# A causal mask added by VectorE in PSUM in place of a mask product on TensorE

### What is the reference?

```python
def _L1_attn_ref(x, Wq, bq, Wk, bk, Wv, bv, Wu, bu):
    b, t, e = x.shape                      # 1, 2048, 64
    h = Wq.shape[1] // e                   # 8
    q = (x @ Wq + bq).reshape(b, t, h, e)
    k = (x @ Wk + bk).reshape(b, t, h, e)
    v = (x @ Wv + bv).reshape(b, t, h, e)
    scores = jnp.einsum('bihe,bjhe->bhij', q, k) / jnp.sqrt(jnp.asarray(e, jnp.float32))
    i = jnp.arange(t)[:, None]
    j = jnp.arange(t)[None, :]
    scores = jnp.where(j >= i, -jnp.inf, scores)
    scores = jnp.where(i == 0, 0.0, scores)
    att = jax.nn.softmax(scores, axis=-1)
    att = jnp.where(i == 0, 0.0, att)
    out = jnp.einsum('bhij,bjhe->bihe', att, v).reshape(b, t, h * e)
    return out @ Wu + bu
```

### Which lines change?

The diagonal blocks for the row maximum no longer get the product with the mask. Instead DVE adds the 128x128 mask (bf16, in SBUF) onto the diagonal part of the block in PSUM, in place, waits for that add, and then takes the maximum as before. The mask on the turned scores stays a product.

```diff
@@ scores_max (TensorE)
                 m = pe.matmul(ps[:, g % 3, 0:w], q1[:, h % 2, q0:q0 + P], k1[:, jc * BANK:jc * BANK + w],
-                              start=True, stop=jc < ic)
-                if jc == ic:
-                    m = pe.matmul(ps[:, g % 3, r * P:(r + 1) * P], identb[:, :], mask_q[:, :], start=False, stop=True)
+                              start=True, stop=True)
                 m.then_inc(s_sm, 1)
@@ take_max (VectorE)
                 dve.wait_ge(s_sm, g + 1)
+                if jc == ic:
+
+                    diag = ps[:, g % 3, r * P:(r + 1) * P]
+                    st.did(dve.tensor_tensor(diag, diag, mask_q[:, :], ALU.add))
+                    st.after()
                 dve.tensor_reduce(mx[:, n % 2, r, jc:jc + 1], ps[:, g % 3, 0:w], AX_X, ALU.max).then_inc(s_mxd, 1)
```

### Where does the old version spend its time?

One profiled execution on the slowest core, in us unless ns is written; L12 is line 12 of the kernel. 1 busy time (PEld: TensorE's weight loads), 2 busy tenths in 40 slices (PEclk: granted clock), 3 DMA queues, 4 the chain that ended last, 5 costly groups with the idle time before them and its releaser, 6 DMA issues.

```text
span 1020.4 us, 13214 instructions
## 1 busy us (share of the span) xinstructions
PE 791.8 (78%) x3959; PEld 551.4 (54%) x3960; DVE 680.5 (67%) x1239; ACT 593.7 (58%) x1162; POOL 635.4 (62%) x586
## 2 busy tenths in 40 slices
PE   1648888742449991799999999999999999349993
PEld 1212222222449981476767777677777676245662
DVE  5368999957476645677667676666666762557776
ACT  3546666622514422466776777767767778238882
POOL 7105666610676616278888888989888889405662
PEclk9968999966669975699999999999999999659997
DMA  4600000056010000000000000000000000000000
GB/s 25 137 0 1 0 1 1 1 95 96 19 56 17 12 18 17 1 1 2 0 2 1 1 1 2 1 1 1 1 1 2 1 1 1 0 0 1 1 1 21
DMA packets 32154, 13.74 MB, mean 13 GB/s; under 512 B 27154, under 2 KB 30359, under 8 KB 32090
## 3 DMA queue, kind: packets, MB, share of 16 engines
q1 hardware_dynamic: 30554, 11.29, 5.6%
q0 software_dynamic: 1536, 1.67, 1.4%
HBM read 9.52 MB, written 3.44 MB: 13 GB/s over the span
## 4 chain that ended last, share of the span: by engine, by line
PE 54%; DVE 19%; POOL 13%; ACT 7%; issue 5%; DMA 1%; POOLq 0%; ACTq 0%; DVEq 0%
POOL arena L647 8%; PE ps L1019 6%; PE ps L1045 5%; PE ps L1064 5%; PE ps L1046 5%; PE ps L948 5%; PE ps L1066 5%; ACT late L1268 3%; PE ps L1155 3%; PE ps L1141 3%; PE ps L1076 2%; POOL plo L722 2%; PE ps L929 2%; DVE mx L1801 2%; POOL late L613 1%
## 5 line engine op out<-in xcount | busy, mean ns | idle before, releaser
L722 POOL TENSOR_TENSOR plo<-arena,phi 128x512 fp32r<-128x512 f32 (+1 forms) x320 | 361.2, 1129 | 68.9 <-ACT arena L1365 32.9
L1801 DVE TENSOR_REDUCE mx<-ps 128x1 f32<-128x512 f32 (+2 forms) x320 | 188.9, 608 | 103.2 <-PE ps L1019 56.5
L1364 ACT ACTIVATE phi<-ps 128x512 fp32r<-128x512 f32 (+1 forms) x320 | 173.2, 541 | 124.5 <-PE ps L1046 76.1
L1365 ACT ACTIVATE arena<-ps 128x512 f32<-128x512 f32 (+1 forms) x320 | 172.7, 540 | 0.0
L647 POOL TENSOR_TENSOR arena<-arena,late 128x512 f32<-128x512 f32 x64 | 81.0, 1267 | 97.0 <-DVE arena L1580 65.4
L1045 PE MATMUL ps<-qk 128*128 128x512 f32 (+1 forms) x320 | 126.2, 394 | 2.0 <-DVE qk L1815 1.9
L1064 PE MATMUL ps<-phi,vx 128*128 128x512 f32 (+1 forms) x320 | 125.5, 392 | 0.0
L1019 PE MATMUL ps<-qk 128*128 128x512 f32 (+2 forms) x320 | 122.5, 398 | 1.4 <-DVE qk L1792 1.4
L1066 PE MATMUL ps<-plo,vx 128*128 128x512 f32 (+1 forms) x320 | 118.6, 371 | 2.6 <-POOL plo L722 2.5
L1046 PE MATMUL ps<-qk 128*128 128x512 f32 (+1 forms) x320 | 117.0, 366 | 0.0
L848 PE MATMUL ps<-arena,ident 128*128 128x512 f32 x128 | 72.0, 645 | 22.1 <-POOL arena L647 22.0
(11 more groups left out here) (343 smaller groups left out, 1556.2 us busy)
## 6 DMA issues: line engine op xcount, KB each, us to landing
w2a_raw<-in_L_ffn_w2s SPq DMA_DIRECT2D x7, 512.0 KB, 8.2
w<-in_L_ffn_w SPq DMA_DIRECT2D x3, 512.0 KB
slots_x<-arena SPq DMA_DIRECT2D x4, 304.0 KB, 3.2
arena<-slots_x SPq DMA_DIRECT2D x1, 912.0 KB, 4.7
w2a_raw<-in_L_ffn_w2s SPq DMA_DIRECT2D x2, 256.0 KB, 5.9
slots_y<-sq SPq DMA_DIRECT2D x4, 128.0 KB, 2.3
slots_y<-xn SPq DMA_DIRECT2D x4, 128.0 KB, 2.4
out_h<-xn SPq DMA_DIRECT2D x1, 512.0 KB, 3.8
```

The costliest lines, as they stand in the source:

```text
L722: pool.tensor_tensor(plo[:, g % RING, lo:BANK], pt[:, g % RING, lo:BANK], phi[:, g % RING, lo:BANK].bitcast(F32), ALU.subtract).then_inc(s ...
L1364: act.activation(phi[:, g % RING, lo:BANK], ps[:, 3 + g % 2, lo:BANK], ACT.Exp)
L1365: act.activation(pt[:, g % RING, lo:BANK], ps[:, 3 + g % 2, lo:BANK], ACT.Exp).then_inc(s_ex, 1)
L1801: dve.tensor_reduce(mx[:, n % 2, r, jc:jc + 1], ps[:, g % 3, 0:w], AX_X, ALU.max).then_inc(s_mxd, 1)
```

### How fast was the old version?

| | |
|---|---|
| time, median of 3 | 1021.89 us |
| profiled execution: its own time | 1022.12 us |
| profiled execution: span | 1020.4 us |
| PE busy | 791.8 us, 78% |
| DVE busy | 680.5 us, 67% |
| POOL busy | 635.4 us, 62% |
| ACT busy | 593.7 us, 58% |
| attention stream, from 500 to 850 us: PE busy per 50 us | 47.01 to 48.58 us |
| the same stretch: POOL, DVE busy per 50 us | 42.44 to 43.77, 31.81 to 35.36 us |
| the same stretch: granted TensorE clock | 1.00 |

### What did the forecast say?

TensorE was taken as the attention stream's nearest bound, with POOL behind it. From 1022 us, 9 us of saved mask products came off and 10 us of DVE adds came on, giving 1023 us, between 1010 and 1035.

### What happened to the run time?

About level: a run takes 0.42% less time than it did.

The change made the kernel a little faster: 1018.20 us, the median of 7 runs (1016.47 to 1019.50), against 1022.38 us in 7 runs before (1020.64 to 1024.11); the ratio is 0.9958, with a 95% interval of 0.9945 to 0.9971. The forecast was 1023 us and no clear change.

The account below looks back on a forecast made before the run.

Parts of the forecast that it names:

- TensorE sets the pace of the later heads: Attention stream: TensorE is the nearest bound, busy 47 to 48.6 of every 50 us; dropping 128 mask products frees about 13 us.
- GpSimd absorbs a third: Attention stream: GpSimd's 1.289 us exponential step outlasts a full step's five products, absorbing perhaps a third; about 9 us stay.
- Each waiting turn pays a whole add, 27 x 0.29 = 8 us: Row turns: each unit's last block is diagonal, so its 0.29 us add directly precedes TensorE's wait, costing 8 us.
- the 27 turns: Row turns: TensorE was said to wait for DVE at 27 of 32, 33.1 us in all.
- The first head loses 2 us by queued adds: First head: blocks come close together, DVE runs back to back and several adds of a unit queue, costing 2 us more.
- 9 us gained and 10 lost: Whole kernel: 9 us kept from dropped mask products, against 10 us for adds at turns and in the first head.
- The faster end that it named: Whole kernel: turns hide the adds and POOL absorbs nothing; 13 us less 2 give 1011 us; faster by over 0.2%: chance 0.34.

### Why the forecast missed a small gain

The forecast was 1023 us, no change; the kernel went from 1022.38 to 1018.20 us. Two stretches of the attention stream are told apart here: the first stretch, from the first score block to the end of head 1, and six later heads, 2 to 7.

**TensorE sets the pace of the later heads: right in size.** It was forecast that each of the 128 mask products costs TensorE about 0.10 us with its weight load, 13 us in all, and that 9 us would remain, as GpSimd absorbs a third. With neither product nor add the attention stream was 9.5 us shorter (458.74 to 449.22 us); in six later heads the gain was 1.14 us a head, so 0.071 us a product (1.14 / 16) came through. The product itself is longer: from a diagonal block of 384 columns to the second 512-column product behind it passed 0.53 us with it and 0.40 us without.

```profile
616.97 0.34 PE L1019 MATMUL ps<-qk 128*128 128x384 f32 x1
...
617.50 0.39 PE L1046 MATMUL ps<-qk 128*128 128x512 f32 x1
```

```profile
619.37 0.34 PE L1019 MATMUL ps<-qk 128*128 128x384 f32 x1
...
619.77 0.40 PE L1044 MATMUL ps<-qk 128*128 128x512 f32 x1
```

(Before and after; the products between are left out.) So something took back part of the gain. The waits at the turns, which end with a GpSimd instruction as told below, grew from 12.8 to 14.5 us in the six heads when the products went, 0.27 us a head; that GpSimd absorbs just a third was not tested, and that the total fits so well may in part be luck. Of the Trainium skill, the page "TensorE: Matmul & The Clock Gate", section "Back-to-back issue gap", gives about 81 ns for a 128-column product in a stream with weight loads; the 0.071 us that came through and the 0.13 us of these lines lie on both sides of it.

**Each waiting turn pays a whole add, 27 x 0.29 = 8 us: this is the step that failed.** The turn is the point where TensorE turns the row maximum into a row, and the forecast had it wait 0.29 us longer for each add in front of it. In the later heads the adds cost nothing. Six heads took 326.69 us with the adds and 326.72 us with neither add nor product; 333.17 us with product and add and 333.53 us with the product alone. Two things were wrong in that step.

First, the count. The profile's list by line, from which the 27 turns were read, adds up the waits of the weight load and of the product, which often are the same wait. Engine by engine, before the change, from 405 to 870 us, the product's own waits are:

```profile
PE ps L1030 <- DVE mhl L1809: 13.1, 11, 1.6
...
PE ps L1030 <- DVE late L1831: 3.5, 6, 0.6
```

and the weight load's:

```profile
PEld ps L1030 <- DVE mhl L1809: 16.6, 10, 2.0
```

13.1 and 16.6 make the 29.6 us, and 11 and 10 the 21 times, on which the forecast rested, but for rounding. TensorE waited at 17 turns, 16.6 us (13.1 + 3.5), 4 of them in the first head.

Second, and worth more, what the wait ends on. The turn needs the row maximum in two parts, and at the longer of a later head's two waiting turns VectorE's first copy of it in SBUF is held back until GpSimd's running instruction is over: this copy of 128x4 elements, 0.17 us where nothing holds it, took 1.00 us before the change and 0.67 us behind an add of 0.28 us, and ended 0.02 to 0.03 us after GpSimd's instruction both times. An add in front of it only shortened the time in which it was held. At the shorter one a VectorE addition of two 128x256 tensors in SBUF is held, 1.54 us before and 1.04 us after, and ends 0.28 us after a GpSimd instruction both times. The waits at the longer turn did rise, from 1.55 to 1.68 us, but with neither add nor product too, to 1.69 us, and with product and add the wait was 1.55 us again: the wait follows the products that went, not the adds that came. That VectorE and GpSimd block each other is in the Trainium skill, page "SBUF — State Buffer", section "SBUF: two separate sides": the port pair that they share is an exclusive lock, held for a whole instruction, where the VectorE operation is in a two-port mode or has two inputs in SBUF. The trace agrees, with the ends above. The mask add itself, on PSUM with the mask from SBUF, was not held (0.292 us in the mean).

**The first head loses 2 us by queued adds: too small.** Its blocks have no earlier head to hide in. With the adds the first stretch took 5.0 us more than with neither (82.35 against 77.34 us), and 5.85 us more than before where the product stayed as well (85.55 against 79.70). With the product put back in head 1 alone, and the adds left in the others, the kernel took 1013.09 us, a ratio to before of 0.9909 (0.9889 to 0.9928). The forecast had no term for TensorE's granted clock, and here it rises later in the kernels that have the adds in head 1. In stretches of 5 us counted from the first score block, the third and the fifth before the change (PE busy, PEld, DVE, ACT, POOL, then the clock) are:

```profile
425.70:430.70 5.00, 3.26 (x21) 1.99 (x19) 4.01 (x10) 2.10 (x7) 3.49 (x4) 0.99 0.00 0
...
435.70:440.70 5.00, 5.00 (x27) 3.80 (x27) 4.23 (x8) 3.76 (x9) 3.95 (x4) 0.96 0.00 0
```

and after it:

```profile
427.94:432.94 5.00, 4.13 (x14) 3.01 (x13) 4.80 (x12) 2.76 (x8) 2.79 (x3) 0.61 0.00 0
...
437.94:442.94 5.00, 5.00 (x17) 4.20 (x17) 2.92 (x7) 2.69 (x6) 2.55 (x2) 0.59 0.02 3
```

0.50 is 1.2 GHz and 1.00 is 2.4 GHz. In the first 5 us of the stream TensorE was busy 4.57 us before and 3.40 us after. In the same third 5 us the clock was 1.00 with neither product nor add, 0.98 with the product put back in head 1 alone, and 0.65 with product and add, so it is the adds of head 1 that delay it. Summed over the first 30 us of the stream, the time that the clock stood below 1.00 is worth 10.4 us at the full clock with the adds and 6.5 us with neither. So the clock can make up at most 3.9 of the 5.0 us; this is an estimate, and an upper bound, as a low clock costs nothing while TensorE waits. With product and add the clock was 0.50 once more, from 469 to 472 us, which is part of its 5.85 us.

**The main cause, in one sum.** Without the products the stream is 9.5 us shorter; the adds give back 5.3 us of it (454.48 - 449.22), nearly all around the first head, because in the later heads VectorE's last steps before a turn were held by GpSimd anyway. 4.26 us remain in the stream, and the medians differ by 4.18 us; that the two agree so closely is partly chance, as the stages ahead of the stream were 2.2 us later with nothing changed there, and those behind it about as much shorter. The forecast had 9 us gained and 10 lost, with 8 of the 10 at turns where the loss was nothing. The faster end that it named, in which the turns hide the adds, is what happened in the later heads; its 2 us for the first head were too little there as well.

### What carries over to other kernels?

Work put on an engine in front of a wait costs nothing as long as something else ends that wait; look at the last operations of the chain, and where a tiny one is far longer than its kind (1.00 us where 0.17 is possible), find out what holds it. Such room can end with a jump, not gradually: one more add of 0.31 us in front of a turn raised its wait by 0.91 us, and the fall of the granted clock behind such waits cost about as much again. A count of waits should be made engine by engine, as one wait can stand in a list twice. And a gain that holds in the steady part should be priced apart from the start, where the same change may lose: here leaving the first head as it was is worth about as much again as the whole change (5.1 us more than the 4.2).

### What was not expected of the hardware?

GpSimd's 128x512 step held a VectorE copy of four columns for up to 0.8 us (1.00 us instead of 0.17), and in the kernels before and after the end of every copy that was held followed GpSimd's end by 0.02 to 0.03 us. One more add of 0.31 us in front of four turns a head cost 2.4 us a head, and three more cost 56 us in the whole kernel: with waits of about 2.6 us in mid-stream the granted clock fell to 0.50 behind four of six, where it had stayed at 1.00 with waits of 1.7 us. And a few adds of 0.29 us in front of the first turns went with a granted clock of 0.61, 10 to 15 us into the stream, where it had been 0.99.
